# A gather kernel's buffer of table rows: room for 18 rows (one tile) in place of 30

## The chip, the cores and the metric

The kernel runs on one core of one Trainium2 chip. The metric is the time of one execution on the device in microseconds; a run's figure is the median of several executions.

## What is computed

The reference is the top of a recommendation model, with 2048 samples, 26 embedding tables of 128 columns (1000 to 125000 rows) and one dense vector of 128 a sample:

```python
e = jnp.stack([tbl_0[ids[:, 0]], ..., tbl_25[ids[:, 25]]], axis=1)
combined = jnp.concatenate([e, r_dense_x[:, None, :]], axis=1)
interact = jnp.einsum('bfd,bgd->bfg', combined, combined)
z = interact[:, _TRIU_I, _TRIU_J]
h = jnp.concatenate([z, r_dense_x], axis=1)
h = jnp.maximum(h @ W_top1 + b_top1, 0.0)
h = jnp.maximum(h @ W_top2 + b_top2, 0.0)
y = h @ W_top3
```

All of it is float32. For each sample, 27 vectors are multiplied with one another, the upper triangle (351 products) and the dense vector go through layers of 512 and 256 units, and one number comes out.

## The kernel before

The 2048 samples are worked in 16 tiles of 128, and two tiles make a half (256 samples, HALVES = 8) for the layers.

**Two ways to fetch rows.** The eight smallest tables (KEPT) are loaded whole into SBUF at the start, and their rows are found by matmuls: DVE builds one-hot columns (`build`, tile `hot`, L761), PE multiplies the table with them (`look_up`, L312 for the first four tables of the first half, L315 and L317 otherwise), and ACT empties the result (`empty_pair`, L537 and L540). The rows of the other 18 tables (GATHERED) come by indirect DMA: GpSimd issues one gather for each table and tile, 128 rows of 512 bytes, into one of the ROWS slots of the tile `rows` (L263). That makes 18 gathers a tile and 288 in all.

**Turns.** The 18 gathers of a tile are in five groups (GROUPS: four of 4 and one of 2). For each group PE waits until its rows have landed (semaphores `rows_landed`), transposes them (`turn`, L279) and raises `turned`; ACT copies the result into `feat` (`empty_turn`, L524). A turn is named here by tile and group: (13,3) is group 3 of tile 13.

**The order on PE** is written out by hand in `even` and `odd`. Turns 0 and 1 of a tile stand between the products of the preceding tile (`products`, L336, 64 matmuls of one instruction form a tile, in four batches); turns 2, 3 and 4 come later, between the look-ups and the layers (`layer1` and `layer2`, L345). In the last tile (`last_odd`) the layers of preceding halves stand between them. DVE and ACT each copy half of every batch of products to `z` (`take`, L510), for which they wait on the semaphore `gram_done` that PE raises.

**Room.** Slots of `rows` are given out in a ring. Before a group's gathers GpSimd waits until the turn that last read these slots is done:

```python
def row_at(t, f):
    return (GATHERED * t + f) % ROWS

def turns_before(t, f):
    x = GATHERED * t + f - ROWS
    return 0 if x < 0 else TURNS * (x // GATHERED) + x % GATHERED // 4 + 1

if turns_before(t, group.stop - 1) > 0:
    pool.wait_ge(turned, turns_before(t, group.stop - 1))
```

With ROWS = 30 the first 30 gathers (all of tile 0 and groups 0, 1 and 2 of tile 1) wait for no turn, and every later group waits for the turn that lies eight turns before its own: groups 0, 1 and 2 of tile t for turns 2, 3 and 4 of tile t - 2, groups 3 and 4 for turns 0 and 1 of tile t - 1.

**At the start** SP issues the loads of the eight kept tables and of the weights, ACT that of the indices; then PE works look-ups and turns of tile 0 by pairs: `look_up(0, 0)`, turn (0,0), `look_up(0, 1)`, turn (0,1) and so on. `look_up(0, 1)` needs the bank that ACT empties with `empty_pair(0, 0)` (L537), and that waits for PE's semaphore `hot_free`.

Of the kernel before, what the change touches and what calls it, by code (L numbers as in the profile page):

```python
# [38 lines left out]
GATHERED = TABLES - KEPT  # L39
GROUPS = [range(f, min(f + 4, GATHERED)) for f in range(0, GATHERED, 4)]  # L40
TURNS = len(GROUPS)
ROWS = GATHERED + 12


FEATS = 2
# [42 lines left out]
# [11 lines that stand above are left out]
def bass_dlrm_tower(nc, dense_t, ids_gathered, ids_kept, gathered, kept, w1, b1, w2, b2, w3, out):  # L99
    with ExitStack() as ctx:  # L100
        def sb(name, shape, dt=F32):
            return ctx.enter_context(nc.sbuf_tensor(name, shape, dt))
# [17 lines left out]
        ids_now = sb("ids_now", [P, TILES, GATHERED], I32)  # L120
        rows = sb("rows", [P, ROWS, D])

# [807 lines left out]
```

How the kernel before makes its waits and increments, by code:

```python
        def pack_rects(eng, t, rects):  # L196
            h, q = t // 2, 32 * (t % 4)
            eng.wait_ge(z_by_act, BATCHES * (t + 1))
            eng.wait_ge(z_by_dve, BATCHES * (t + 1))
            for i in rects:
                (g, height), at = RECTS[i], RECT_AT[i]
                eng.dma_start(zp[h % 2][at:at + height, 0:WIDTH, P * (t % 2):P * (t % 2 + 1)],
                              z[q:q + height, g - 1:g - 1 + WIDTH, :]).then_inc(packed[t % 4], 16)
# [3 lines left out]
            def load_ids(h):  # L207
                if h > 0:
                    sp.wait_ge(ids_few_ready, h)
                sp.dma_start(ids_few[:], ids_kept[:, h * HALF:(h + 1) * HALF].rearrange("(p k) s -> p k s", k=2)
                             ).then_inc(ids_few_landed, 16)
# [1 line left out]
            def load_dense(h):  # L214
                if h > 0:
                    sp.wait_ge(dense_put, 2 * h)
                sp.dma_start(dense[:], dense_t[:, h * HALF:(h + 1) * HALF]).then_inc(dense_landed, 16)
# [1 line left out]
            def pack(t):  # L219
                h = t // 2
                if t % 2 == 0:
                    if h >= 2:
                        sp.wait_ge(mlp_done, OUTS * (h - 2) + HID1 // P)
                    sp.dma_start(zp[h % 2][:, ZP_CHUNKS - 1, :], dense_t[:, h * HALF:(h + 1) * HALF]
                                 ).then_inc(packed_dense[h % 2], 16)
                pack_rects(sp, t, range(len(RECTS)) if t < TILES - 1 else range(LAST_BY_SP))
# [341 lines left out]
            def zp_packed(t):  # L569
                act.wait_ge(packed[t % 4], PACK * (t // 4 + 1))
```

## Time and profile before

| | |
|---|---|
| median of 3 runs | 617.61 us (616.75 to 618.72) |
| the profiled execution's own time | 617.61 us |
| its span, first to last instruction | 615.8 us |
| PE busy | 447.5 us (73%), 2976 matmul records |
| DVE busy | 229.4 us (37%) |
| ACT busy | 235.6 us (38%) |
| GpSimd busy | 306.7 us (50%), 294 instructions |
| mean granted TensorE clock | 0.823 of full speed |

All times of the trace count from the start of the span; 1.8 us of the execution's own time lie outside it. A row of the timeline gives start, duration, engine, line, operation, tiles and count, and in brackets how long the engine had been idle and what ended that: an instruction or a DMA, "issue" where the profile shows nothing that it waited for, or "remote" where no event of the trace explains the wait. A row of the windows view gives the stretch, its length, for each engine the busy time and instructions in it, the granted clock, the DMA engines' busy share and GB/s.

### The profile page before, as it was taken

What the parts mean: (1) busy time and instruction counts of PE and PEld (TensorE: products, weight loads), DVE (VectorE), ACT (ScalarE), POOL (GpSimd) and SP (SyncE); (2) the same over time, 40 slices, a digit from 0 to 9 for tenths busy, and PEclk for the clock granted to TensorE, in tenths of its full rate; (3) what the DMA queues carried; (4) which work ended last, traced back from release to release, by engine and by line L of the source; (5) the groups of instructions that cost most, each with busy time, mean ns of one, the idle gap of its engine ahead of it and who ended that gap; (6) DMA issues with size and microseconds to landing.
All of it is one profiled execution on the core that took longest, in us unless ns stands there. A gap on an engine that the chain in (4) does not pass through costs nothing.

```text
span 615.8 us, 8012 instructions
## 1 busy us (share of the span) xinstructions
PE 447.5 (73%) x2976; PEld 403.5 (66%) x2976; DVE 229.4 (37%) x713; ACT 235.6 (38%) x429; POOL 306.7 (50%) x294
## 2 busy tenths in 40 slices
PE   6009975484887859595887939787595958779977
PEld 5008874373776739594786929676494937779976
DVE  6016780153425316260434406171352604342322
ACT  2005641142424316251532505353361515337624
POOL 6753887447373655547363562717365373630000
PEclk9658988578678869898795967879597987969989
DMA  8811122111121111211120111202111111200000
GB/s 227 250 38 27 30 58 57 34 29 49 44 58 30 50 40 42 59 36 51 31 66 26 42 50 26 69 21 54 40 46 44 39 53 30 64 24 14 22 13 1
DMA packets 21637, 30.54 MB, mean 50 GB/s; under 512 B 6960, under 2 KB 15864, under 8 KB 21472
## 3 DMA queue, kind: packets, MB, share of 16 engines
q0 software_dynamic: 9216, 18.89, 11.6%
q1 hardware_dynamic: 12041, 10.91, 6.9%
q8 instruction: 24, 0.39, 0.3%
q10 hardware_dynamic: 343, 0.24, 0.1%
q14 instruction: 13, 0.11, 0.1%
HBM read 26.86 MB, written 0.01 MB: 44 GB/s over the span
## 4 chain that ended last, share of the span: by engine, by line
PE 67%; issue 20%; another core or an unknown queue 6%; DVE 3%; ACT 3%; DMA 0%; ACTq 0%; DVEq 0%
PE ps_gram L336 22%; PE ps_feat L315 12%; PE ps_feat L317 12%; PE ps_mlp L345 10%; PE ps_feat L279 5%; PE ps_feat L289 2%; DVE hot L761 2%; PE ps_feat L312 2%; PE ps_mlp L411 1%; ACT feat L524 1%; PE ps_mlp L352 1%; ACT feat L537 1%; DVE z L510 1%; DVE w_lo L747 1%
## 5 line engine op out<-in xcount | busy, mean ns | idle before, releaser
L263 POOL DMA_INDIRECT rows<-in_tbl,ids_now x288 | 306.0, 1063 | 243.7 <-PE ps_feat L279 155.8
L336 PE MATMUL ps_gram<-feat 128*123 128x108 f32 x1024 | 148.9, 301 | 47.0 <-issue 39.4
L336 PEld LDWEIGHTS ps_gram<-feat 128*123 128x123 f32 x1024 | 137.8, 215 | 54.0 <-issue 46.6
L315 PE MATMUL ps_feat<-hot,table_hi 125*128 125x256 f32 x480 | 135.2, 313 | 35.0 <-issue 32.8
L761 DVE TENSOR_SCALAR hot<-ids_all,row_no 125x256 fp32r<-125x256 f32 x512 | 143.6, 355 | 41.8 <-issue 16.3
L317 PE MATMUL ps_feat<-hot,table_lo 125*128 125x256 f32 x480 | 134.5, 312 | 31.5 <-issue 31.1
L510 DVE COPY z<-ps_gram 27x208 f32<-27x208 f32 x128 | 46.9, 366 | 280.4 <-remote 190.9
L317 PEld LDWEIGHTS ps_feat<-hot,table_lo 125*128 125x128 f32 x480 | 102.9, 214 | 44.3 <-issue 44.1
L315 PEld LDWEIGHTS ps_feat<-hot,table_hi 125*128 125x128 f32 x480 | 102.6, 214 | 39.7 <-issue 36.1
L510 ACT COPY z<-ps_gram 27x208 f32<-27x208 f32 x128 | 41.6, 325 | 211.7 <-remote 144.1
L524 ACT COPY feat<-ps_feat 128x512 f32<-128x512 f32 (+1 forms) x80 | 75.7, 976 | 28.1 <-remote 15.9
L279 PE MATMUL ps_feat<-ident,rows 128*128 128x128 f32 x288 | 48.5, 289 | 10.1 <-issue 8.1
L537 ACT COPY feat<-ps_feat 128x256 f32<-128x256 f32 x32 | 19.7, 615 | 93.1 <-PE ps_feat L317 46.9
L279 PEld LDWEIGHTS ps_feat<-ident,rows 128*128 128x128 f32 x288 | 35.9, 150 | 14.7 <-issue 14.3
L312 PE MATMUL ps_feat<-hot,table_lo_before 125*128 125x256 f32 x64 | 18.3, 455 | 30.3 <-ACT stage L540 30.1
L312 PEld LDWEIGHTS ps_feat<-hot,table_lo_before 125*128 125x128 f32 x64 | 14.8, 234 | 33.7 <-ACT stage L540 30.3
L345 PE MATMUL ps_mlp<-zp_hi,w_hi 128*128 128x256 f32 x112 | 33.9, 303 | 0.0
L345 PE MATMUL ps_mlp<-zp_lo,w_hi 128*128 128x256 f32 x112 | 31.6, 282 | 0.0
L345 PE MATMUL ps_mlp<-zp_hi,w_lo 128*128 128x256 f32 x112 | 31.6, 282 | 0.0
L747 DVE TENSOR_TENSOR hid_lo<-hid_lo_before,hid_hi 128x256 fp32r<-128x256 f32 x32 | 13.6, 426 | 44.3 <-ACT hid_hi L595 39.3
L345 PEld LDWEIGHTS ps_mlp<-zp_hi,w_hi 128*128 128x128 f32 x112 | 21.3, 190 | 1.7 <-issue 1.7
L289 PE MATMUL ps_feat<-ids_few_no,ident_r 4*128 4x512 f32 x32 | 16.8, 542 | 7.6 <-ACT ids_few_no L548 4.6
(57 smaller groups left out, 323.6 us busy)
## 6 DMA issues: line engine op xcount, KB each, us to landing
rows<-in_tbl,ids_now POOLq DMA_INDIRECT x288
table_lo_before<-in_tbl SPq DMA_DIRECT2D x8, 448.0 KB
dense<-in_dense_t SPq DMA_DIRECT2D x8, 128.0 KB
w_lo_before<-in_w SPq DMA_DIRECT2D x1, 1024.0 KB
zp_lo_before<-in_dense_t SPq DMA_DIRECT2D x8, 128.0 KB
zp_lo_before<-z SPq DMA_DIRECT2D x15, 39.0 KB
zp_lo_before<-z SPq DMA_DIRECT2D x15, 36.0 KB
w_lo_before<-in_w SPq DMA_DIRECT2D x1, 512.0 KB
```

The source lines that it names most:

```text
L263: nc.gpsimd.indirect_dma_start(rows[:, row_at(t, f), :], None, gathered[f], bass.IndirectOffsetOnAxis(ap=ids_now[:, t, f:f + 1], axis=0),) ...
L279: mm = nc.tensor.transpose(ps_feat[at % 2][:, k * P:(k + 1) * P], rows[:, row_at(t, f), :], ident[:])
L289: nc.tensor.matmul(ps_feat[at % 2][:], ident_r[:, p:p + 1].broadcast_to([PAIRS, P]), ids_few_no[:].rearrange("p k s -> p (k s)"), start=Tr ...
L312: mm = nc.tensor.matmul(result, table[:, CHUNK_AT[n] + ch, :], columns.bitcast(F32), start=first, stop=last)
L315: nc.tensor.matmul(result, table_hi[:, CHUNK_AT[n] + ch, :], columns, start=first, stop=False)
L317: mm = nc.tensor.matmul(result, table_lo[:, CHUNK_AT[n] + ch, :], columns, start=False, stop=last)
L336: mm = nc.tensor.matmul(ps_gram[at % 2][0:FOUR, c, 0:4 * F], four[:, 0:FOUR], four.rearrange("d (j f) -> d j f", f=FPAD)[:, :, 0:F], start ...
L345: mm = nc.tensor.matmul(ps_mlp[at % 2][:, 0:HALF], w[:, c, n * P:(n + 1) * P], x[:, c, :], start=(c == 0 and k == 0), stop=(c == ZP_CHUNKS ...
L510: op = copy(z[q:q + F, :, 32 * j + BATCH * b:32 * j + BATCH * (b + 1)], ps_gram[at % 2][32 * j:32 * j + F, :, F * j + 1:F * (j + 1)].rearr ...
L524: copy(feature(t, group.start, group.stop), by_group(ps_feat[at % 2][:, 0:P * len(group)].rearrange("d (f s) -> d f s", s=P))).then_inc(em ...
L537: copy(feature(2 * h, GATHERED + first, GATHERED + stop), by_group(found[:, :, 0:P]))
L761: op = nc.vector.tensor_scalar(hot[0:VROWS, u % HOTS, c, :], ids[0:VROWS, k, :], row_no[0:VROWS, no + UNIT * i + c:no + UNIT * i + c + 1], ...
```

## The change

ROWS becomes GATHERED, that is 18 in place of 30:

```diff
-ROWS = GATHERED + 12
+ROWS = GATHERED
```

`row_at` now gives table f of every tile the slot f, and `turns_before` for group n of tile t the turn (t - 1, n), five turns before the group's own in place of eight. `rows` takes 6 KB less of each partition. PE, DVE, ACT and SP carry the same instructions in the same order. On GpSimd, at the start of its gathers (`rows` is the ring of slots, `ids_now` holds the indices, `turned` counts PE's turns):

```order
 L263 DMA rows<-in_tbl,ids_now 128x128 [waits ids_landed]
-L263 DMA rows<-in_tbl,ids_now 128x128 x29
+L263 DMA rows<-in_tbl,ids_now 128x128 x17
+L263 DMA rows<-in_tbl,ids_now 128x128 [waits turned]
+L263 DMA rows<-in_tbl,ids_now 128x128 x3
+L263 DMA rows<-in_tbl,ids_now 128x128 [waits turned]
```

Only 18 gathers, not 30, are issued before the first wait for a turn, and groups 0, 1 and 2 of tile 1 get a wait of their own. From there on the waits stand at the same places, with other counts. Which group a turn sets free:

| turn done | before, group (gathers) | now, group (gathers) |
|---|---|---|
| 0 | 3 of the next tile (4) | 0 of the next tile (4) |
| 1 | 4 of the next tile (2) | 1 of the next tile (4) |
| 2 | 0 of the tile after next (4) | 2 of the next tile (4) |
| 3 | 1 of the tile after next (4) | 3 of the next tile (4) |
| 4 | 2 of the tile after next (4) | 4 of the next tile (2) |

## Rows read from the trace of the kernel before

**Rows 1.** The page: the chain by engine, and the costliest group's row.
```profile
PE 67%; issue 20%; another core or an unknown queue 6%; DVE 3%; ACT 3%; DMA 0%; ACTq 0%; DVEq 0%
...
L263 POOL DMA_INDIRECT rows<-in_tbl,ids_now x288 | 306.0, 1063 | 243.7 <-PE ps_feat L279 155.8
```

**Rows 2.** Windows view, seven stretches at the start and in tiles 12 and 13.
```profile
3.20:16.60 13.40, 11.56 (x40) 8.63 (x40) 9.12 (x28) 2.86 (x5) 10.32 (x11) 1.00 1.03 267
16.70:45.80 29.10, 0.00 (x0) 0.00 (x0) 1.84 (x6) 0.00 (x0) 18.25 (x20) 0.57 0.50 142
414.80:424.30 9.50, 9.50 (x80) 8.48 (x79) 2.01 (x4) 5.35 (x9) 7.65 (x7) 1.00 0.22 56
424.30:441.50 17.20, 6.27 (x31) 4.89 (x30) 0.73 (x2) 2.02 (x4) 10.47 (x12) 0.68 0.18 47
447.00:454.70 7.70, 7.70 (x64) 7.32 (x63) 4.42 (x17) 4.02 (x9) 4.13 (x4) 1.00 0.14 34
454.80:464.20 9.40, 9.40 (x83) 9.21 (x81) 2.66 (x9) 5.12 (x10) 7.57 (x7) 1.00 0.26 67
464.20:473.60 9.40, 2.77 (x8) 1.81 (x8) 0.00 (x0) 0.00 (x0) 4.90 (x6) 0.70 0.20 53
```

**Rows 3.** Timeline of GpSimd: first and thirtieth gather, and the next one.
```profile
3.23 1.09 POOL L263 DMA_INDIRECT rows<-in_tbl,ids_now  x1 [1.78 <-DMA ids_now<-in_ids_gathered]
...
39.80 0.94 POOL L263 DMA_INDIRECT rows<-in_tbl,ids_now  x1 [0.30 <-issue]
46.14 0.94 POOL L263 DMA_INDIRECT rows<-in_tbl,ids_now  x1 [5.40 <-remote]
```

**Rows 4.** Timeline of PE at the start: the first look-up and turn (0,0).
```profile
7.50 8.71 PE L312 MATMUL ps_feat<-hot,table_lo_before 125*128 125x256 f32 x32 [0.19 <-DVE hot L761]
16.04 0.60 PE L279 MATMUL ps_feat<-ident,rows 128*128 128x128 f32 x4
```

**Rows 5.** Timeline of ACT: it empties the first look-up.
```profile
45.85 0.60 ACT L537 COPY feat<-ps_feat 128x256 f32<-128x256 f32 x1 [33.97 <-remote]
```

**Rows 6.** DMA view, 30 to 40 us: all packets, and those of the gathers' queue.
```profile
DMA packets 256, 0.52 MB, mean 52 GB/s; under 512 B 128, under 2 KB 128, under 8 KB 256
...
q0 software_dynamic: 256, 0.52, 19.7%
```

**Rows 7.** Timeline of GpSimd, tile 12: gathers 1, 10 and 12 in a row, and the next.
```profile
454.76 1.93 POOL L263 DMA_INDIRECT rows<-in_tbl,ids_now  x1 [2.68 <-PE ps_feat L279]
...
467.19 0.94 POOL L263 DMA_INDIRECT rows<-in_tbl,ids_now  x1 [0.30 <-issue]
...
469.68 0.94 POOL L263 DMA_INDIRECT rows<-in_tbl,ids_now  x1 [0.30 <-issue]
475.52 1.10 POOL L263 DMA_INDIRECT rows<-in_tbl,ids_now  x1 [4.89 <-PE ps_feat L279]
```

**Rows 8.** Timeline of GpSimd: the first gather of the first and of the last streak of twelve.
```profile
174.31 0.94 POOL L263 DMA_INDIRECT rows<-in_tbl,ids_now  x1 [1.20 <-PE ps_feat L279]
...
525.88 1.99 POOL L263 DMA_INDIRECT rows<-in_tbl,ids_now  x1 [2.89 <-PE ps_feat L279]
```

**Rows 9.** Timeline of DVE in the same stretch.
```profile
473.62 0.75 DVE L510 COPY z<-ps_gram 27x208 f32<-27x208 f32 x2 [12.96 <-remote]
```

**Rows 10.** Timeline of PE in the same stretch: a matmul of a look-up.
```profile
465.83 0.38 PE L317 MATMUL ps_feat<-hot,table_lo 125*128 125x256 f32 x1 [1.45 <-issue]
```

**Rows 11.** Timeline of GpSimd, 70 to 90 us: the last of group (2,0), then two more.
```profile
70.49 0.94 POOL L263 DMA_INDIRECT rows<-in_tbl,ids_now  x1 [0.31 <-issue]
...
82.27 6.88 POOL L263 DMA_INDIRECT rows<-in_tbl,ids_now  x1 [0.30 <-issue]
89.45 1.03 POOL L263 DMA_INDIRECT rows<-in_tbl,ids_now  x1 [0.30 <-issue]
```

**Rows 12.** Timeline of PE: turn (2,0).
```profile
95.21 0.60 PE L279 MATMUL ps_feat<-ident,rows 128*128 128x128 f32 x4
```

**Rows 13.** Timeline of PE, last tiles: turns (14,2), (14,3) with (14,4), and (15,2).
```profile
555.44 0.60 PE L279 MATMUL ps_feat<-ident,rows 128*128 128x128 f32 x4
557.32 0.82 PE L279 MATMUL ps_feat<-ident,rows 128*128 128x128 f32 x6
...
571.05 0.60 PE L279 MATMUL ps_feat<-ident,rows 128*128 128x128 f32 x4
```

## The prediction

> **What bounds the kernel now.** I read the page first. GpSimd's gathers are the costliest group, 288 of them with 306.0 us busy, and the chain that ended last is 67% PE and 20% "issue", time in which PE waited for nothing that the profile shows [rows 1]. That is over 120 us without a named cause, so I looked for where it lies, in the timeline of every engine and then in the windows view.
>
> It lies in the streaks of gathers. I call a streak what GpSimd issues without a pause of more than 0.6 us. At the start the streak is 30 long: gather 1 begins at 3.23 us and gather 30 at 39.80, so (39.80 - 3.23) / 29 = 1.26 us each; the next one stands until 46.14 for turn (0,0) [rows 3]. PE's record of turn (0,0) is at 16.04, and that of the look-up ahead of it ends at 16.2 [rows 4]. Yet ACT, which waits only for the semaphore of that look-up, starts at 45.85 after 33.97 us of idling, ended by "remote" [rows 5]. From 16.7 to 45.8 us PE and ACT are busy 0 us, DVE 1.84 and GpSimd 18.25 [rows 2]. Loads don't explain it: from 30 us on all 256 packets that moved are gathers' [rows 6]. What PE finished became known 45.8 - 40.7 = 5.1 us after the last gather of the streak.
>
> The same picture comes back in a regular pair of tiles. A streak of twelve begins at 454.76 and its twelfth gather ends at 470.6 [rows 7]. For its first 9.4 us PE is busy all the time. Then, from 464.2 to 473.6, PE is busy 2.77 us of 9.4 and DVE and ACT not at all [rows 2]; PE's matmuls come one by one after "issue" gaps such as 1.45 us [rows 10], and DVE's copy of products waits 12.96 us until 473.62, ended by "remote" [rows 9]. That is 3.0 us after the last gather. In the streak of 18 that begins at 414.8, 9.5 us go well and then 17.2 badly; beside the four gathers from 447.0 on PE is busy 7.70 us of 7.70 [rows 2]. So a streak harms nobody for some 9.5 us. What comes after is a **dead stretch**, up to some 3 us past its last gather: PE's semaphore increments come late, its matmuls trickle, and the rest wait. GpSimd is ahead of PE in all of this, and a long streak is the room's doing: how many gathers are free to go in a row.
>
> **The change, part by part.** The sum is made against the profiled execution's own time of 617.6 us, which is also the median of the runs shown.
>
> *The start.* The first streak is 18 gathers, not 30. It ends 12 x 1.26 = 15.1 us earlier, and with it the dead stretch; turn (0,1) and all behind it move up. That is on the path, as three engines stand still there [rows 2]. Bounds: 17.2 us if the increments then come 3.0 us after the last gather and not 5.1, and 13 us if the loads, which are through by 30 us [rows 6], hold them back a little. I take **-15.1**.
>
> *Pairs of tiles.* Each turn frees one group, as before, but the sizes are dealt out anew. GpSimd's streaks come from the turns that lie close together: (even,2) to (odd,1) free 4+4+4+4+2 = 18 before and 4+4+2+4+4 = 18 now; (odd,2) frees 4 in both; (odd,3), (odd,4) and (even,0) free 12 before and 4+2+4 = 10 now; (even,1) frees 2 before and 4 now. So 18, 4, 12, 2 becomes 18, 4, 10, 4. The 4 cost nothing, by the four at 447.0. The ten still pass 9.5 us, but their last gather ends at 468.1 rather than 470.6 [rows 7], so the dead stretch is 9.4 - 2.5 = 6.9 us. Of a dead stretch PE uses 2.77 / 9.4 = 0.29 [rows 2], which it has to make up, so 2.5 x 0.71 = 1.8 us are won. There are six streaks of twelve, the first at 174.31 and the last at 525.88 [rows 8]: 6 x 1.8 = **-10.6**. Bounds: 9 us, if PE has more to make up at the lower clock (0.70 granted in the mean there, against 1.00 ahead of it [rows 2]), and 15 us if all of 2.5 counts.
>
> *The tail.* Twelve gathers that ran early must run late. Turns (14,2), (14,3) and (14,4) at 555.44 and 557.32 [rows 13] now free the ten last gathers, where before the last ones went with turn (14,1). By the timing of the ten in rows 7 they begin at 556.1 and end at 569.5, dead from 565.5 to 572.5: 7 us, of which PE uses 0.29. That costs **+4.9**, with 3 as the lower bound (what PE does there, layers and products, waits for little) and 6.5 as the upper (the half clock, which lasts beyond the stretch).
>
> *Tiles 1 to 3.* GpSimd starts them 12 gathers later against PE, where a gather can take 6.88 us instead of 0.94 [rows 11]. Group (2,0) ended at 71.43 and its turn came at 95.21 [rows 11, 12], 23.8 us later. Less 12 x 1.26, and less one more slow gather (5.9), 2.8 us are left, about a landing; PE may wait up to 4 us here. Against that, turn (2,0) comes so close ahead of the next dead stretch that the streak from 89.45 on [rows 11] may be cut by a wait one group earlier, 4 x 1.26 = 5 us. I take **0**, bounds -5 and +4.
>
> The added waits themselves sit on GpSimd alone, with only gathers behind them. PE is the one that would feel them, and in the regular pairs it doesn't: from the turn that frees a group to the group's own turn there is now one whole tile, 615.8 / 16 = 38 us in the mean, and even a full streak of 18 takes 18 x 1.26 = 22.7. In the tail the four gathers of (15,2) run from 556.1 to about 562, and its turn is at 571.05 [rows 13].
>
> A rule speaks against the change. The Trainium skill, "DMA: Bandwidth & Descriptors", section "Rules for kernel authors", advises to issue a DMA early and to wait on its semaphore late, so that its cost overlaps compute. By that alone, less room can only bring waits, as in the late part of rival 4: 617.6 to 622. The slack just worked out says that this trace has more lead than it needs.
>
> Sum: 617.6 - 15.1 - 10.6 + 4.9 + 0 = **596.8 us**. With all bounds at their ends, 583 to 606.
>
> **Rivals.**
> 1. *Only the start pays.* What the ten win is given back, because PE, DVE and ACT have the same work to catch up after the dead stretch. Then 617.6 - 15.1 + 4.9 = 607.4. For it: PE does use 2.77 us of a dead stretch. Against it: DVE and ACT do nothing at all in it.
> 2. *The ten stay harmless.* The onset may depend on the 9th or 10th gather rather than on time. Then each of six streaks wins 9.4 x 0.71 = 6.6 us, and the tail costs nothing: 617.6 - 15.1 - 39.8 = 562.7. Against it: PE's first gap begins at 465.83 - 1.45 = 464.4 [rows 10], ahead of the 8th gather (467.19 less 2 x 1.25 [rows 7]).
> 3. *Gathers are not the cause.* The pauses would be PE's own or the loads', and the streaks only beside them; the time stays at 617.6. Against it: onset and end follow streaks of 30, 18 and 12. The Trainium skill, "SBUF — State Buffer", section "SBUF: two separate sides", holds that a DMA and a compute operation cannot slow one another, as their ports are disjoint; by that rule this rival would be the case. The idle 29.1 us beside 20 gathers speak against it.
> 4. *Slower: gathers that cost nothing early cost something late.* If the loads hold ACT at the start, shortening the first streak wins nothing, and the twelve moved gathers pay where PE has work: up to 4 us in tiles 1 to 3 and 6.5 in the tail, 617.6 + 10.5 = 628.1. It decides if ACT's L537 still starts near 45 us. Against it: the packets of rows 6.
>
> **How the numbers follow.** The forecast has a chance of 0.60, rival 1 of 0.20, rival 2 of 0.07, rival 3 of 0.06, rival 4 of 0.07. The time is that of the forecast, 597 us. The range takes in the forecast's bounds and rival 1 with the same uncertainty, 584 to 610, about 0.8. About 0.3% (1.9 us) is what a measurement can tell from no change here. The forecast and rivals 1 and 2 are faster, 0.87; rival 3 is the same, 0.06; rival 4 slower, 0.07.
>
> **What would show it.** Right: ACT's first L537 starts near 29 to 32 us; GpSimd's streaks are 18, 4, 10, 4; the dead stretch in the ten is near 7 us; a streak of ten stands near the end, with "issue" gaps on PE; "issue" in the chain falls. Wrong: L537 still near 45 us (rivals 3 and 4), streaks of ten without gaps (rival 2), turns of tiles 1 to 3 that end an idle time of PE by a gather, or pairs of tiles that last as long as before (rival 1).

## The result, and the profile after

| | before | changed |
|---|---|---|
| median of 12 runs each, same chip | 617.18 us (606.35 to 619.43) | 579.27 us (569.95 to 591.87) |
| ratio, 95% interval | | 0.9406 [0.9327, 0.9484] |
| the profiled execution's own time, span | 617.61, 615.8 us | 575.54, 573.7 us |
| mean granted TensorE clock | 0.823 | 0.848 |

The change makes the kernel faster by 6%, nearly twice what was forecast (597 us), and the time lies below the range (584 to 610). Its executions also lie further apart than those of before; a possible reason comes below. A ratio here leaves out, for either kernel, executions more than 1.5% above its fastest, so it can differ from the quotient of the medians.

The page of the changed kernel, the chain by engine and the gathers' row:

```profile
PE 69%; issue 16%; another core or an unknown queue 6%; ACT 5%; DVE 3%; DMA 1%; ACTq 0%; DVEq 0%
...
L263 POOL DMA_INDIRECT rows<-in_tbl,ids_now x288 | 296.8, 1031 | 221.6 <-PE ps_feat L279 129.8
```

"Issue" fell from 20% to 16% of a shorter span [rows 1]: from some 123 us to 92.

The windows view, with the columns as in front (length, then PE, PEld, DVE, ACT and POOL busy, granted clock, DMA share, GB/s): the start, and the streak of ten that begins at 278.09:

```profile
16.70:29.00 12.30, 1.52 (x10) 1.10 (x8) 0.64 (x3) 0.00 (x0) 6.71 (x8) 0.66 0.97 278
278.10:287.60 9.50, 9.31 (x81) 9.01 (x79) 2.75 (x9) 5.16 (x10) 7.67 (x7) 1.00 0.27 68
287.60:294.20 6.60, 1.94 (x7) 1.58 (x7) 0.01 (x1) 0.01 (x1) 2.94 (x4) 0.70 0.21 54
```

The timelines of ACT (its first emptying of a look-up) and of DVE (its copies of products, after the ten at 278.09 and in the tail):

```profile
29.10 0.60 ACT L537 COPY feat<-ps_feat 128x256 f32<-128x256 f32 x1 [17.23 <-remote]
```

```profile
294.19 0.75 DVE L510 COPY z<-ps_gram 27x208 f32<-27x208 f32 x2 [10.21 <-remote]
...
522.26 1.53 DVE L510 COPY z<-ps_gram 27x208 f32<-27x208 f32 x4 [15.65 <-remote]
```

The first emptying came 16.75 us earlier than in [rows 5]. The ten have the dead stretch that was worked out for them: 6.6 us (6.9 forecast), in which PE is busy 1.94 / 6.6 = 0.29, with DVE's copy 16.1 us after the streak's start, where it was 18.9 with the twelve [rows 7, 9].

**Where the 42 us came from.** From the start of some turns in both traces (us from the start of the span):

| part | points | before | after | gained | forecast |
|---|---|---|---|---|---|
| start | ACT's first L537 | 45.85 | 29.10 | 16.8 | 15.1 |
| tiles 1 to 3 | from there to turn (2,2) | 88.5 | 80.8 | 7.6 | 0 |
| six pairs of tiles | (2,2) to (14,0) | 396.1 | 374.3 | 21.8 | 10.6 |
| tail | (14,0) to the end | 85.4 | 89.5 | -4.1 | -4.9 |
| all | | 615.8 | 573.7 | 42.1 | 20.8 |

Start and tail came as forecast, and pairs and tiles 1 to 3 won 19 us more. Pair by pair, from (2,2), (4,0), (6,0), (8,0), (10,0) and (12,0) on, they won 5.2, 1.8, 1.3, 8.7, 3.7 and 1.1 us. Three of them won about the forecast 1.8, the other three 17.6 together. The timeline of GpSimd shows what these three have in common, in the streaks that begin with the group of turn (7,2), in a pair that won little, and with that of turn (9,2), in one that won much:

```profile
237.21 3.18 POOL L263 DMA_INDIRECT rows<-in_tbl,ids_now  x1 [5.04 <-PE ps_feat L279]
...
255.68 0.94 POOL L263 DMA_INDIRECT rows<-in_tbl,ids_now  x1 [0.30 <-issue]
256.93 0.94 POOL L263 DMA_INDIRECT rows<-in_tbl,ids_now  x1 [0.30 <-issue]
...
305.92 2.33 POOL L263 DMA_INDIRECT rows<-in_tbl,ids_now  x1 [2.09 <-PE ps_feat L279]
...
323.54 0.94 POOL L263 DMA_INDIRECT rows<-in_tbl,ids_now  x1 [0.30 <-issue]
327.67 0.94 POOL L263 DMA_INDIRECT rows<-in_tbl,ids_now  x1 [3.19 <-remote]
```

The first streak goes on from its 14th gather (255.68) to its 15th without a pause; it is 18 long. The second stops after 14 gathers for 3.19 us and then issues four. Both times GpSimd waits at this place for the odd tile's turn 1, and that turn was long done. The view of the turns' line (L279) in the two stretches, first and last start at the end of "270/272/…":

```profile
L279 PE MATMUL ps_feat<-ident,rows x18: 270/272/328, 236.3 to 245.8; 128*128 128x128 f32 x18
...
L279 PE MATMUL ps_feat<-ident,rows x18: 270/272/330, 305.0 to 314.5; 128*128 128x128 f32 x18
```

Its last matmul ends 8.9 us after the streak's start in both, at 246.1 and 314.8. In the one GpSimd went on at once; in the other it learned of the turn 12.9 us late. So the wait that the change put ahead of the last four gathers can itself be caught by the dead stretch, and the pause that follows ends it: the four that remain harm nobody. In the kernel before, this wait stood ahead of two gathers only, and two of its six streaks were cut there, at 16.

The onset is not at 9.5 us in every streak, and an increment due ahead of it can be late too. Beside the first of these two streaks PE is busy for 13.0 us, beside the second for 10.4, while the late increment of the second was due 8.9 us after its start:

```profile
237.20:250.20 13.00, 12.77 (x103) 11.34 (x103) 3.85 (x10) 6.50 (x13) 10.55 (x9) 1.00 0.21 53
305.90:316.30 10.40, 10.19 (x83) 8.96 (x82) 2.27 (x5) 5.36 (x9) 8.25 (x8) 1.00 0.21 51
```

In the third cut streak, that of turn (3,2) at 110.80, the increment of turn (3,1) was due 7.0 us after the start, at 117.8, and GpSimd went on at 131.59. What decides between a cut and none is not shown. In the five regular pairs of this trace (those from (4,0) on) the streaks with a slow first gather (2.60, 3.18, 2.73 us) went through and those with a quicker one (2.33, 1.88) were cut, but in `e1_waits18_room30` below one with 2.13 went through and one with 2.33 was cut.

Nor are the 17.6 us all the cuts' doing, as pairs also differ from execution to execution. With the waits of before, five regular pairs in the trace of before and five in that of `e3_start_only` below take 67.2 to 73.9 us, 71.0 in the mean. With the waits of the change, in its own trace and in that of `e1_waits18_room30`, six without a cut take 65.4 to 70.0, 67.5 in the mean, and four with a cut 64.1 to 66.7, 65.6 in the mean. So a pair without a cut is worth about 3.4 us, twice the forecast 1.8, and a cut some 1.9 more. The first pair, from (2,2), takes 40.4 in `e1_waits18_room30` without a cut and 39.5 here with one, against 44.7 before. Cuts come in some pairs of some executions, which could also spread the times.

### The profile page after: what moved, and what is told of

Read it like the earlier page. It is cut to its first block, busy times and chain, and to the rows that moved or that the text cites. A ratio compares the mean times of both kernels' runs of the same rounds, so it can differ in the third digit from the quotient of the medians.

```text
span 573.7 us, 8012 instructions
## 1 busy us (share of the span) xinstructions
PE 445.0 (78%) x2976; PEld 401.5 (70%) x2976; DVE 233.8 (41%) x713; ACT 235.5 (41%) x429; POOL 297.4 (52%) x294
## 3 DMA queue, kind: packets, MB, share of 16 engines
q0 software_dynamic: 9216, 18.89, 12.8%
## 4 chain that ended last, share of the span: by engine, by line
PE 69%; issue 16%; another core or an unknown queue 6%; ACT 5%; DVE 3%; DMA 1%; ACTq 0%; DVEq 0%
PE ps_gram L336 23%; PE ps_feat L315 12%; PE ps_feat L317 12%; PE ps_mlp L345 11%; PE ps_feat L279 5%; PE ps_feat L289 2%; ACT feat L524 2%; PE ps_feat L312 2%; DVE hot L761 2%; PE ps_mlp L411 1%; PE ps_mlp L352 1%; ACT feat L537 1%; DVE w_lo L747 1%; DVE z L510 1%
## 5 line engine op out<-in xcount | busy, mean ns | idle before, releaser
L263 POOL DMA_INDIRECT rows<-in_tbl,ids_now x288 | 296.8, 1031 | 221.6 <-PE ps_feat L279 129.8
L336 PE MATMUL ps_gram<-feat 128*123 128x108 f32 x1024 | 146.8, 302 | 35.4 <-issue 26.0
L761 DVE TENSOR_SCALAR hot<-ids_all,row_no 125x256 fp32r<-125x256 f32 x512 | 147.8, 362 | 32.3 <-remote 20.1
L317 PE MATMUL ps_feat<-hot,table_lo 125*128 125x256 f32 x480 | 132.7, 308 | 22.3 <-issue 21.6
L279 PE MATMUL ps_feat<-ident,rows 128*128 128x128 f32 x288 | 50.1, 291 | 16.4 <-issue 11.8
L537 ACT COPY feat<-ps_feat 128x256 f32<-128x256 f32 x32 | 19.6, 612 | 86.1 <-PE ps_feat L317 48.7
L279 PEld LDWEIGHTS ps_feat<-ident,rows 128*128 128x128 f32 x288 | 36.3, 150 | 20.8 <-issue 20.6
L345 PEld LDWEIGHTS ps_mlp<-zp_hi,w_hi 128*128 128x128 f32 x112 | 21.8, 194 | 3.0 <-issue 2.9
```

Of the source, the lines that this page charges most:

```text
L263: nc.gpsimd.indirect_dma_start(rows[:, row_at(t, f), :], None, gathered[f], bass.IndirectOffsetOnAxis(ap=ids_now[:, t, f:f + 1], axis=0),) ...
L279: mm = nc.tensor.transpose(ps_feat[at % 2][:, k * P:(k + 1) * P], rows[:, row_at(t, f), :], ident[:])
L317: mm = nc.tensor.matmul(result, table_lo[:, CHUNK_AT[n] + ch, :], columns, start=False, stop=last)
L336: mm = nc.tensor.matmul(ps_gram[at % 2][0:FOUR, c, 0:4 * F], four[:, 0:FOUR], four.rearrange("d (j f) -> d j f", f=FPAD)[:, :, 0:F], start ...
L345: mm = nc.tensor.matmul(ps_mlp[at % 2][:, 0:HALF], w[:, c, n * P:(n + 1) * P], x[:, c, :], start=(c == 0 and k == 0), stop=(c == ZP_CHUNKS ...
L537: copy(feature(2 * h, GATHERED + first, GATHERED + stop), by_group(found[:, :, 0:P]))
```

## The experiments

Every run is given as its median with the ratio to the kernel before on the same chip and its 95% interval.

### Waits or buffer

`e1_waits18_room30` keeps 30 slots and only waits as if there were 18:

```diff
-    x = GATHERED * t + f - ROWS
+    x = GATHERED * t + f - GATHERED
```

> Room for 30 rows as before, but the waits of room 18 (group n of a tile waits for turn n of the preceding tile). Streak theory (a streak of gathers harms from some 9.5 us after its start until 3 us after its last gather, whatever the room): the same time as the changed kernel, 570 to 590 us, with ACT's first L537 near 29 us and streaks of 18, 4, 10, 4 or 14, 4, 4, 10, 4. Rival (the size of the buffer or the addresses behind it matter): near 617 us.

Measured: 579.85 us, 0.9443 [0.9393, 0.9494], the changed kernel's time. The first L537 is at 28.70 us. Within the noise of the two runs, what the change does it does by its waits, and not by the size or the addresses of the buffer.

### Start and later tiles apart

`e3_start_only` has the new waits in tiles 0 and 1 alone, `e4_late_only` from tile 4 on alone (both with 30 slots):

```diff
-    x = GATHERED * t + f - ROWS
+    x = GATHERED * t + f - (GATHERED if t <= 1 else ROWS)
```

```diff
-    x = GATHERED * t + f - ROWS
+    x = GATHERED * t + f - (ROWS if t <= 3 else GATHERED)
```

> Room 30; tile 1 waits as with room 18, all later tiles as before. Streak theory: L537 near 29 us, 16.7 us earlier than before; the twelve gathers are made up for in tiles 1 to 3, in a longer streak there, so part of it is given back; the pairs of tiles keep streaks of 18, 4, 12, 2: 600 to 612 us. Rival (only the start pays): 595 us or less, as much as the changed kernel won at the start and in tiles 1 to 3 (24 us).

> Room 30; tiles 0 to 3 wait as before, from tile 4 on as with room 18. Streak theory: the start stays (L537 near 46 us), the streaks of 12 become 10, some of the 18 are cut to 14 and 4, and a streak of 10 stands in the tail: the changed kernel's win from tile 3 on (21.8 us less 4.1 in the tail), 595 to 605 us. Rival (only the start pays): 617 to 622 us.

Measured: start alone 613.58 us, 0.9915 [0.9859, 0.9970]; later tiles alone 590.3 us, 0.9489 [0.9405, 0.9573]. The start alone missed its expected range on the slow side, the later tiles on the fast side. GpSimd in the run with the start alone:

```profile
52.11 0.94 POOL L263 DMA_INDIRECT rows<-in_tbl,ids_now  x1 [0.79 <-remote]
...
82.35 0.94 POOL L263 DMA_INDIRECT rows<-in_tbl,ids_now  x1 [0.30 <-issue]
88.30 0.95 POOL L263 DMA_INDIRECT rows<-in_tbl,ids_now  x1 [5.01 <-PE ps_feat L279]
```

ACT's first L537 is at 28.76 there, as early as with the whole change. But with the waits of 30 slots GpSimd then catches up in one streak of 24 gathers, from 52.11 to 83.3, 1.31 us from one to the next, and its dead stretch gives most of the 17 us back: turn (2,2) is at 128.4 against 134.3 before and 109.9 with the change. The changed kernel has a long streak at this place too, 22 gathers from 39.91 to 72.3, but several of them are slow, 1.50 us from one to the next, and PE is busy 26.7 of the 34.4 us until the next gather, where with the 24 it is 24.0 of 36.2. So the gain at the start is kept only with the new waits in tiles 2 and 3. What tiles 1 to 3 win of themselves is less sure: in the trace of the later tiles alone, with the waits of before, they take 82.7 us from L537 to turn (2,2), against 88.5 before and 80.8 with the change. By the ratio the later tiles, the tail's loss included, are worth about 31 us, where the forecast had 10.6 - 4.9.

### The cut by itself

`e9_cut14_room18` is the changed kernel with a pause of about 3 us (two clears of 1400 columns) ahead of group 1 of tiles 4, 6, ... 14, so that a streak of 18 is cut at 14 at the latest. In this run and in those with a pause below, GpSimd clears a tile that nothing reads.

```diff
+                    if n == 1 and t % 2 == 0 and t >= 4:
+                        for k in range(2):
+                            if 2 * (t // 2 - 2) + k > 0:
+                                pool.wait_ge(paused, 2 * (t // 2 - 2) + k)
+                            nc.gpsimd.memset(pause[:], 0.0).then_inc(paused, 1)
```

> The changed kernel (room 18) with a pause of some 3 us on GpSimd (two clears of a tile of 1400 columns) ahead of group 1 of each even tile from 4 on. Where the streak of 18 was cut after 14 by itself (three of six in the changed kernel's profile), nothing changes; the other three become 14 and 4 as well. If the cut is what won more in the pairs of tiles than was forecast, each newly cut one wins some 6 to 7 us: 552 to 566 us, and less spread between executions. Rival (the cut costs as much as it saves): 575 to 585 us.

Measured: 559.86 us (555.12 to 564.3), 0.9107 [0.9047, 0.9167]. A pause of GpSimd in each even tile from 4 on, with no work taken away, wins another 3%, and the spread falls from 22 us (12 runs) to 9 (6 runs). So a cut pays by itself, and the prediction has no term for it. In its trace all six streaks of 18 are cut, one of them at 10, and some streaks of ten are split into 6 and 4 as well; the five regular pairs take 63.7 us in the mean.

### Between the two sizes

`e2_room24` has 24 slots (`ROWS = GATHERED + 6`).

> Room for 24 rows. Streak theory: the first streak is 24 gathers, so ACT's first L537 comes 6 x 1.26 = 7.5 us after that of room 18, near 37 us; in a regular pair of tiles the turns free 18, 6, 8, 4 gathers, and the 8 end at about 10 us, so the second dead stretch of a pair shrinks to some 3 us or vanishes: 560 to 585 us, no slower than room 18 although the start is worse. Rival (the less room the better, in proportion): halfway between 617 and 579, near 598 us.

Measured: 548.8 us, 0.8916 [0.8874, 0.8958], better than either size, and than expected. At the start it loses 5 us to the change (first L537 at 34.32, streak of 22). In the pairs its streaks are 18, 6, 4, 4 and 4: this room splits the ten, and a pair takes 62.9 us (299.8 to 362.7 in its trace). Time is not monotonic in room, as it goes by where the waits cut the streaks.

### A wait for each landing

`e5_land30`, `e6_land24` and `e7_land18` let GpSimd wait, ahead of each group, until the rows of the group ahead have landed, with 30, 24 and 18 slots:

```diff
+                    if n > 0:
+                        pool.wait_ge(rows_landed[t % 2][n - 1], 16 * len(GROUPS[n - 1]) * (t // 2 + 1))
+                    elif t > 0:
+                        pool.wait_ge(rows_landed[(t - 1) % 2][TURNS - 1], 16 * len(GROUPS[TURNS - 1]) * ((t - 1) // 2 + 1))
```

> Room 30 and its waits for turns as before; besides, GpSimd waits ahead of each group until the rows of the group just ahead have landed, a pause of some 1.5 us after every four gathers. Streak theory (a pause breaks a streak; four in a row harm nobody, whatever the room): no dead stretches, also not at the start; ACT's first L537 ahead of 20 us, 'issue' in the chain under 8%; 480 to 530 us, bound by PE or by GpSimd's own 18 x 1.26 + 5 x 1.5 = 30 us a tile. Rival (gathers cost PE so much each, wherever they stand; or less room is what helps): 600 to 620 us, since room and number of gathers are those of before.

> Room 24 with the same pause for the landing of the group ahead. Streak theory: as with room 30 and the pause, 480 to 530 us, the difference between the rooms within 2%. Rival (turn waits are what breaks streaks best): no better than room 24 alone, 549 us.

> Room 18 with the same pause. Streak theory: 480 to 540 us, as the others; with the shortest lead the turns may wait for rows where GpSimd needs 30 us a tile, then some 10 to 20 us above room 30. Rival as for room 24.

Measured: 612.15 us, 1.0064 [1.0010, 1.0117]; 613.53 us, 1.0056 [1.0003, 1.0110]; 613.53 us, 1.0064 [1.0001, 1.0127]. All three missed their expected times, by over 70 us. Of the run with 30 slots the page's chain, GpSimd's waits, PE's longest wait and ACT's first emptying (L541 there):

```profile
POOL 35%; DMA 33%; issue 16%; PE 14%; ACT 1%; ACTq 0%; DVE 0%; POOLq 0%
```

```profile
POOL rows L267 <- DMA rows<-in_tbl,ids_now: 136.2, 52, 7.1
```

```profile
PE ps_feat L283 <- DMA rows<-in_tbl,ids_now: 151.7, 48, 7.8
```

```profile
15.83 0.60 ACT L541 COPY feat<-ps_feat 128x256 f32<-128x256 f32 x1 [5.17 <-PE ps_feat L316]
```

The dead stretches are gone with 30 slots too: ACT starts at 15.83, released by PE's look-up, and PE's "issue" waits, added up over its lines, come to 1.4 us in place of 111.4 before (the 16% of the chain are GpSimd's). The three sizes agree, so with such a pause the room plays no part. But the price was mis-sized. I had put a pause at 1.5 us; in the 52 waits that the trace puts down to a landing GpSimd stood 136.2 / 52 = 2.6 us each, and became the bound. That makes 18 x 1.25 + 5 x 2.6 = 35.5 us a tile, or 568 us; what the rest went to was not worked out. What pays is a pause shorter than this.

### The pace

`e8_pace24` clears 256 columns after every gather, in the kernel with 24 slots; `e10_pace24_128`, `e13_pace24_320` and `e11_pace24_384` 128, 320 and 384 columns; `e12_pace18` and `e14_pace18_384` do the same with 18 slots:

```diff
                         ).then_inc(rows_landed[t % 2][n], 16)
+                        if GATHERED * t + f > 0:
+                            pool.wait_ge(paused, GATHERED * t + f)
+                        nc.gpsimd.memset(pause[:], 0.0).then_inc(paused, 1)
```

> Room 24; after every gather GpSimd clears a small tile of its own (256 columns), so gathers are some 0.5 us further apart, 1.7 to 1.9 us each, without a longer pause. If what harms is the rate (what gathers leave behind is worked off a little more slowly than every 1.26 us): no dead stretches, 500 to 540 us. If what harms is the number in a row without a real pause: dead stretches as with room 24 from the 8th gather on, and longer, since the streaks last longer: 555 to 600 us.

> Room 24, a clear of 128 columns after every gather instead of 256: some 1.30 to 1.35 us a gather. If what harms is a rate just under one gather in 1.26 us: between room 24 alone (549) and the 256 columns (528), 525 to 545 us, with dead stretches that begin later in a streak.

> Room 24, a clear of 384 columns: some 1.6 us a gather, 29 us a tile. If the rate is what harms, no dead stretches at all; but GpSimd becomes the bound, 16 x 29 = 464 us and the start and the tail: 520 to 550 us. Rival (a longer pause keeps helping): under 520 us.

> Room 24 and a clear of 320 columns after each gather (period about 1.56 us, from 1.46 with 256 columns and 1.67 with 384). Rate theory, with GpSimd as the other end: at 256 columns some dead stretches are left (528 us), at 384 hardly any but PE waits 58 us for rows (514 us); in between 508 to 522 us, with 'issue' on PE below the 256-column run's and waits for rows below 58 us. Rival (the 384-column run is better only by its spread): 520 to 530 us.

> Room 18 with a clear of 256 columns after every gather, 1.45 us each. Rate theory: no long dead stretches here either, so the rooms come close: 520 to 545 us against 528 for room 24; with the shorter lead PE may wait a little for rows.

> Room 18 at the same 1.67 us a gather. If room 18 with 256 columns was slow only through dead stretches that were left, the slower pace takes them out here too, and GpSimd's 18 x 1.67 = 30 us a tile sets both rooms alike: 512 to 522 us. If room 18 loses by its own waits (GpSimd stands for turns and cannot make that up at this pace), GpSimd waits for turns stay above 30 us and the time is 530 to 550 us.

Measured, with the median time from one gather to the next and PE's waits added up over its lines ("issue", and those for rows):

| slots, columns cleared | us | ratio [95%] | a gather, us | PE "issue", us | PE for rows, us |
|---|---|---|---|---|---|
| 24, none | 548.8 | 0.8916 [0.8874, 0.8958] | 1.25 | 62.3 | 0 |
| 24, 128 | 542.21 | 0.8741 [0.8654, 0.8827] | 1.34 | 58.7 | 0.4 |
| 24, 256 | 527.81 | 0.8598 [0.8454, 0.8743] | 1.44 | 38.0 | 15.9 |
| **24, 320** | **499.51** | **0.8179 [0.8092, 0.8266]** | 1.53 | 7.4 | 44.7 |
| 24, 384 | 514.25 | 0.8373 [0.8301, 0.8444] | 1.61 | 5.7 | 58.0 |
| 18, 256 | 555.52 | 0.8966 [0.8877, 0.9055] | 1.44 | 51.5 | 8.4 |
| 18, 384 | 518.2 | 0.8468 [0.8380, 0.8555] | 1.59 | 5.0 | 53.9 |

The page's chain by engine with 24 slots, at 320 and at 384 columns:

```profile
POOL 79%; issue 9%; PE 8%; DMA 1%; ACT 1%; ACTq 1%; DVE 0%
```

```profile
POOL 71%; PE 15%; issue 8%; another core or an unknown queue 2%; DMA 1%; ACT 1%; ACTq 1%; DVE 0%
```

Slower gathers make a faster kernel. With 24 slots and 320 columns PE's "issue" waits have all but gone although a streak there runs to 91 gathers without a pause; what remains is GpSimd's own pace. So it is not the length of a streak that does the harm but its rate; a streak at 1.25 us runs for some 9 to 13 us before PE stands (9.4 at 454.76 before, 9.5 at 278.09 and 13.0 at 237.21 after the change). Of the expected times three missed: 384 and 320 columns came out below theirs, and 18 slots with 256 columns above (520 to 545). The time of 384 columns lies in the range of their rival (a longer pause keeps helping), which the better time of 320 refutes. A clear also cost less than expected, so that 256 columns give 1.44 us a gather and not 1.7 to 1.9. The table's columns settle the last: that run still has 51.5 us of "issue", and with 384 columns 18 slots have 5.0 and come within 1.2% of 24. The version with 320 columns is the best of the study: it beats both kernels, the changed one by 13% (0.8179 against 0.9406).

### What in a gather does it

`e15_half_bytes` halves the bytes, `e16_half_rows` the rows, and `e17_plain` takes the index away, all three with 18 slots:

```diff
-                            rows[:, row_at(t, f), :], None, gathered[f],
+                            rows[:, row_at(t, f), 0:64], None, gathered[f].rearrange("n (h k) -> (n h) k", h=2),
```

```diff
-                            rows[:, row_at(t, f), :], None, gathered[f],
-                            bass.IndirectOffsetOnAxis(ap=ids_now[:, t, f:f + 1], axis=0),
+                            rows[0:64, row_at(t, f), :], None, gathered[f],
+                            bass.IndirectOffsetOnAxis(ap=ids_now[0:64, t, f:f + 1], axis=0),
```

```diff
-                        nc.gpsimd.indirect_dma_start(
-                            rows[:, row_at(t, f), :], None, gathered[f],
-                            bass.IndirectOffsetOnAxis(ap=ids_now[:, t, f:f + 1], axis=0),
+                        nc.gpsimd.dma_start(
+                            rows[:, row_at(t, f), :], gathered[f][0:P, :]
```

> Room 18 with gathers of 128 rows of 256 bytes in place of 512: the same number of gathers and of packets, half the bytes. Left out: half of each gathered row, which is cleared once instead, and the half fetched is another row's. If the bytes that a gather moves set the dead stretches, they shrink and the time goes to 515 to 550 us; if the number of gathers or packets does, the time stays at the change's, 568 to 592 us, with a streak's dead stretch at the same 9.5 us from its start.

> Room 18 with gathers of 64 rows of 512 bytes in place of 128: the same number of gathers, half the packets and half the bytes. Left out: the rows of the other 64 samples of a tile, cleared once. If packets (or descriptors) set the dead stretches, hardly any are left and the time is 500 to 545 us, unless GpSimd issues them at about twice the rate, which its mean of 1031 ns a gather will show. If each gather as such costs the same whatever it moves, the time stays at 568 to 592 us.

> Room 18 with plain DMAs in place of indirect ones, from the same engine and with the same semaphores: each fetches the first 128 rows of its table. Left out: the lookup by index. If the index (scattered rows) belongs to what holds PE up, the dead stretches go, provided that GpSimd issues a DMA about every 1.25 us as now: ACT's first emptying of a look-up starts well before 29 us and the time is 490 to 550 us. If any DMA that GpSimd issues at that rate does it, the first emptying stays near 29 us and the time at 565 to 592 us. If GpSimd issues them much faster, or without a record of its own, the streaks' times tell which of the two it is nearer to.

Measured: half the bytes 568.76 us, 0.9351 [0.9247, 0.9455]; half the rows 576.34 us, 0.9407 [0.9311, 0.9503]; plain DMAs 408.37 us, 0.6724 [0.6642, 0.6806]. The changed kernel's ratio is 0.9406. Of half the bytes the gathers' queue (packets, MB, share), a streak of ten and the two windows and DVE's copy that belong to it:

```profile
q0 software_dynamic: 9216, 9.46, 7.8%
```

```profile
274.19 2.01 POOL L266 DMA_INDIRECT rows<-in_tbl,ids_now  x1 [2.59 <-PE ps_feat L282]
```

```profile
274.20:283.70 9.50, 9.50 (x83) 9.25 (x81) 2.77 (x9) 5.15 (x10) 7.67 (x7) 1.00 0.21 49
283.70:290.30 6.60, 1.75 (x7) 1.20 (x6) 0.03 (x1) 0.03 (x1) 2.95 (x4) 0.82 0.16 32
```

```profile
290.27 0.75 DVE L513 COPY z<-ps_gram 27x208 f32<-27x208 f32 x2 [10.19 <-remote]
```

Onset (PE busy for 9.5 us) and end (16.1 us after the streak's start) are those of the whole gathers. The run with half the rows has the same: a streak from 418.34, DVE's copy at 434.38. Its expectation said that the packets are halved too, and the trace corrects it: the queue's packets are 9216 in all of these runs, 32 a gather. A gather takes GpSimd 1024 ns with half the bytes and 985 with half the rows, against 1031.

With plain DMAs: GpSimd's first streak, ACT's first emptying (L536 there), and on the page the queue and the DMAs' row:

```profile
3.09 9.61 POOL L263 DMA_DIRECT2D rows<-in_tbl  x18 [1.63 <-DMA ids_now<-in_ids_gathered]
```

```profile
16.16 0.61 ACT L536 COPY feat<-ps_feat 128x256 f32<-128x256 f32 x1 [5.81 <-PE ps_feat L311]
```

```profile
q0 software_dynamic: 9216, 18.89, 16.0%
...
L263 POOL DMA_DIRECT2D rows<-in_tbl x288 | 166.1, 584 | 189.5 <-PE ps_feat L278 182.8
```

Eighteen of them go in 9.61 us, 0.53 each, more than twice the rate of the gathers, with the same bytes, packets and semaphores. Nothing is held up: PE is busy 381.6 of 408.4 us at a mean granted clock of 0.983, and the time is below the expected 490 to 550 us, which took 1.25 us a DMA for granted. So it is not the bytes, nor the packets, nor the increments that a DMA posts, nor the number of DMAs; it hangs on the index. The run changes two things with it, what GpSimd does for a DMA and where the rows lie (the first 128 of a table in place of scattered ones). That half the scattered rows change nothing speaks for the first; the two are not separated. Nor do the plain DMAs test a long streak at that rate: the first 18 end at about the 9.5 us from which the gathers do harm, and the one streak that lasts longer, 14.2 us, has 14 DMAs.

## Why the prediction was right and wrong

- **The bound** was read rightly: streaks of gathers hold PE up, and the change shortens them. Rival 3 (gathers are not the cause) is refuted: with the gathers at another pace or without an index, the same instructions on PE, DVE and ACT take 499.5 and 408.4 us.
- **The start** (-15.1): 16.8, inside its bounds of 13 to 17.2. The loads don't hold ACT up. But that this gain stays was taken for granted, and the start alone keeps only some 5 us of it by the ratio.
- **Tiles 1 to 3** (0, bounds -5 and +4): 7.6 won, beyond the bound. The mechanism named for that bound, a streak cut earlier by a wait, fits the trace: where one of 34 gathers ran from 61.97 to 116.7 before, there are now 22, 4, 10 and 4. How much of the 7.6 is the change's stays open, as the waits of before gave 88.5 us in one trace and 82.7 in another, where the 34 fell into 18, 4 and 12.
- **Pairs of tiles** (-10.6): 21.8, beyond the bound of 15. This is the step that failed, in two ways. The first is the size of what the ten win. Their dead stretch is 6.6 us as forecast (6.9), but a pair without a cut is some 3.4 us shorter in the mean, where the sum has 1.8 and its upper bound 2.5; why, the runs don't show. That three such pairs won 1.1 to 1.8 us against the same pairs of before is in part luck, as one pair takes 67.2 us in the trace of before and 73.2 in another with the same waits. The second is a term that is missing. The streaks of 18 were taken as "18 before and 18 now", because the turns set free as many gathers in both. But the order within them changed: the wait for turn (odd,1) stands ahead of four gathers now and stood ahead of two before, and a dead stretch delays the increments for GpSimd as it does for ACT. The text said of PE that its increments come late and didn't ask what a late increment does to GpSimd's own waits. Three of six streaks were cut so, for some 2 us each by the pairs' mean times; a cut in every pair wins another 3% (559.86 us).
- **The onset.** "A streak harms nobody for some 9.5 us" is too simple: PE was busy for some 9 to 13 us beside a streak, and an increment due 7.0 us after a streak's start was already late.
- **The tail** (+4.9): 4.1. **The added waits** cost PE nothing, as worked out.
- **Rivals.** Rival 1 (only the start pays) is the wrong way round: the start alone gives 613.58, the later tiles alone 590.3. Rival 2 (ten stay harmless) gives 562.7, by a hair nearer to the measured time than the forecast, but that is luck: ten do harm, from 9.5 us on. Rival 4 needs L537 near 45 us; it is at 29.1.
- Rival 3's rule, the Trainium skill's "SBUF — State Buffer", section "SBUF: two separate sides", holds that a DMA and a compute operation cannot slow one another, as their ports are disjoint. Of the transfer the runs agree: half the bytes leave the dead stretch at 6.6 us, and plain DMAs move all the bytes at twice the rate without one. That the gathers were therefore innocent, which I made of it with a chance of 0.06, doesn't follow.
- The rule against the change, the Trainium skill's "DMA: Bandwidth & Descriptors", section "Rules for kernel authors" (issue early, wait late), is the other way round here for gathers with an index: issuing each some 0.28 us later takes 24 slots from 548.8 to 499.5 us, at 44.7 us of waits for rows.

**Open.** Through what an indexed gather at 1.25 us holds up PE's matmuls and increments, and why it takes 9 us of them and more, the profiles don't show; nor why a pair without a cut wins more than its shorter dead stretch. That the cuts account for the spread of the changed kernel's executions is argued from two traces and from the smaller spread with all streaks cut, and is not shown.

## What to carry to other kernels

Where engines stand at "issue" or "remote" for no reason that the profile shows, set their gaps against what GpSimd issues meanwhile, and if it is DMAs with an index, slow them down before shortening anything else: pause a little after each until the "issue" gaps go, and stop where PE begins to wait for rows. When a signal comes late, ask who else waits for signals, the engine that causes the delay included. A change of room, order or group size that only moves such waits can win or lose by where it cuts a streak, so that between two sizes a third may be best.

## What the hardware showed unexpectedly

Ten or more indexed gathers back to back, 1.25 us apart, hold up three engines after some 9 to 13 us, though GpSimd itself is busy only 0.94 of each 1.25 us; at 1.53 us, 91 in a row hold up none for long (7.4 us of "issue" on PE in the whole run). Neither half the bytes nor half the rows changes the onset, while plain DMAs of the same 64 KB every 0.53 us, 18 in a row at most, do no harm. After the last gather of a group GpSimd waited 2.6 us in the mean for the rows' landing. With fewer dead stretches the mean granted clock rises too: 0.823 before, 0.848 in the changed kernel, 0.911 at 320 columns and 0.983 with plain DMAs.
